# A transformer layer on one Trainium2 core: front work two sequences ahead, the FIR stage by channel halves, query blocks in the order of their use

## The chip, the cores and the metric

The kernel is written by hand for one core of a Trainium2 chip: TensorE (PE), VectorE (DVE), ScalarE (ACT), GpSimd (POOL) and SyncE (SP), which here only issues DMAs. Each engine runs its own instruction list in order and waits on semaphores. Each fp32 product shows as two matmul instructions, each with its weight load (PEld); a transpose of 128x128 shows as one. The metric is the device time of one launch in microseconds.

## The reference

Sixteen sequences of 512 image tokens and 32 text tokens, 256 channels, fp32.

```
h = einsum('bhid,oi,od->bho', x, weighted_sum, weight)      # x: 16 x 512 x 256 x 4
h = concatenate([h, txt], axis=1)                           # 16 x 544 x 256
h = h + attn(layernorm(h))
h = h + ffn(layernorm(h))
```

`attn` takes q, k, v = silu(causal convolution of 4 taps over h @ W), beta = sigmoid(h @ b_w), a delta rule in chunks of 32 tokens over 4 heads (with the inverse of a lower triangle), and three causal FIR filters of v for each channel: short (3 taps), long (31) and wide (64). A gate made of their statistics and of h mixes short, long, wide, the delta output and v. `ffn` is latent attention of 16 heads with rotated queries (half of each head's 64 dimensions) and a causal softmax, then a mixture of 8 experts, the best 2 of each token, and one shared expert.

## The kernel before

Tokens lie in five tiles, four of 128 and the last of 32. There are three stages, and each ends for all 16 sequences before the next one begins.

**First pass.** `body(i)` runs, for each engine, an order written by the planner `placed()`: 42 groups (`DELTA`, 0 to 41), each holding a piece of the delta rule of sequence i and, behind it, pieces of the front work of sequence i+1. A group of tile t holds a step of the state chain ("chunk", L935, L942) and steps of the inverse of tile t+1 (L877, L884, L894, L904, L909); groups 32 to 39 hold the chunks of tile 3 and the 32x32 inverse of the last tile, groups 40 and 41 the last tile's chunk. The front work is, in order: "turn" (x transposed on PE, L806, copied to `xT` by ACT), "project" (tokens to channels, L817), "mean" and "squares" (layer norm), "recip" (DVE; its last step loads ACT's Silu table), "qkv" (L837), "conv" on DVE, "beta" (L844), "bturn" (L850) and "short" on DVE. "turned" pieces (L862) turn q, k, v and short back to tokens; "root" is a square root on ACT (L1451). `put(engine, n, own, ...)` places a piece in group n; `own` = 1 says that it belongs to the next sequence. Before sequence 0, `FRONT` runs its front work alone. `xT` and `z` share their space, as do `xs` and what lies ahead of it. SP issues in one order: x of sequence i+2, 8 rows of the tap table `TZD` (L669), v to `VD` and `FT`, short to `FT`, h and its norm, the delta output.

**FIR stage.** `V` holds windows of 64 tokens in halves of 128 rows: 8 sequences x 9 windows x 256 channels. For each channel one product (L986) multiplies its 128x128 Toeplitz matrix, of which a slice of 16 channels is one load of taps into a ring of four (L691), with 72 columns, and ACT (L1522) and DVE (L1896) in turn copy groups of up to 6 channels from PSUM back into `V`. Two rounds of 8 sequences: load V (L708, L710, rows of 1 KB), 256 channels, store to `FT` (L720, L722, from 64 partitions). The arena that V lies in is that of the first pass.

**Second pass.** For each sequence `attention(i)` and `rest(i)`. In attention PE makes 8 query blocks m of two heads each (L1119), ACT copies them (L1580) into a ring of two, PE makes the swapped product (L1130), DVE rotates (L2026 to L2030). Then 26 units of score products (`UNITS`, L1150, PSUM banks 0 and 1 or 2 and 3 by turns): unit n's scores, DVE's masking minimum and its maximum (`top`, L2043 and L2050), ACT's exponentials (`soften`, L1603), transposes (L1184) copied by DVE (L2056) or ACT (L1617), products with v (L1195). Unit n+2's scores are made ahead of unit n's transposes. The output of tile t, `heads_out(t)` (L2069), frees PSUM bank 6 for the next tile's first product with v.

Of the kernel before, what the change touches and what calls it, by code (L numbers as in the profile page):

```python
# [31 lines left out]
BATCH = 8  # L32
# [3 lines left out]
PER_BANK = 6  # L36
# [37 lines left out]
SLOTS = turned_slots()  # L74
TURN = (4, 5, 7)
# [36 lines left out]
def placed():  # L112


    pe, act, dve = ([[] for _ in DELTA] for _ in range(3))
# [4 lines left out]
    for n, (t, what) in ((0, (0, "s")), (1, (1, "k")), (2, (1, "q")), (3, (1, "v")), (4, (1, "s")), (5, (2, "s")),  # L120
# [13 lines left out]
    for n in range(2 * 8):  # L134
        put(pe, 4 + n * 9 // 16, 1, "project", n // 8, n % 8)
        put(act, 4 + n * 9 // 16, 1, "project", n // 8, n % 8)
    put(pe, 14, 1, "mean")
    put(dve, 15, 1, "mean")
    put(act, 16, 1, "mean")
    put(pe, 17, 1, "squares")  # L140
    put(act, 17, 1, "squares")
    for k in range(4):
        put(dve, 18 + k, 1, "recip", k)
    put(act, 21, 1, "recip", 3)
    for n in range(6):
        for a in range(2):
            put(pe, 21 + 2 * n + a, 1, "qkv", n, a)
            put(act, 21 + 2 * n + a, 1, "qkv", n, a)
            for j in (2 * a, 2 * a + 1):
                put(dve, 23 + 2 * n + a, 1, "conv", n, j)  # L150
        put(act, 25 + 2 * n, 1, "conv", n, CONV - 1)
    for a in range(2):
        put(pe, 33 + a, 1, "beta", a)
    put(act, 36, 1, "beta", 1)
    put(pe, 37, 1, "bturn")
    put(act, 37, 1, "bturn")
    for n in range(2 * FIRS[0]):
        put(dve, 35 + n, 1, "short", n // 2, n % 2)
# [4 lines left out]
FRONT = [[part[1:] for group in engine for part in group if part[0]] for engine in PLACED]  # L163


def schedule(engine, front):

    order = []
    for n, group in enumerate(DELTA):
        order += [("delta",) + part for part in group]  # L170
        order += [part for part in PLACED[engine][n] if front or not part[0]]
    return order
# [67 lines left out]
def build(nc, x, txt, consts, tokw, tokws, wqn, wlat, weights, out, nseq=B):  # L240
    ctx = ExitStack()
    with ctx:
# [98 lines left out]
        V = view(take(BATCH * NWIN * C), BATCH * NWIN * C, "p (w c) -> p w c", c=C)  # L341
# [173 lines left out]
        lw_out = signal("lw_out", 0)  # L515
# [88 lines left out]
        ON_PE, ON_ACT_A, ON_DVE = (schedule(engine, True) for engine in range(3))  # L604
        LAST_PE, LAST_ACT, LAST_DVE = (schedule(engine, False) for engine in range(3))
# [6 lines left out]
        for g0 in range(0, C, GROUP):  # L612
# [11 lines left out]
        def _(sp):  # L624
# [25 lines left out]

            sp.sem_inc(d_out.sem, d_out.start)
# [6 lines left out]
            for b in range(KB):  # L658
                sp.dma_start(WRD[P * b:P * b + P], wr[:, b, :, :]).then_inc(wr_out.sem, 16)
            store_h(0)  # L660
            sp.wait_ge(wr_out.sem, 16 * KB)
            sp.wait_ge(*xT_ps(0, 9))
            load_x(1)
            for i in range(nseq):
# [10 lines left out]
                if i + 1 < nseq:  # L675
                    store_h(i + 1)
                sp.wait_ge(*o_done(i, T))
# [3 lines left out]
            sp.wait_ge(tz_out.sem, nseq * 8 * 16)  # L681
            sp.wait_ge(v_out.sem, nseq * 64)
            sp.wait_ge(*s_out(nseq, 0))
            sp.wait_ge(*d_out(nseq, 0))
            sp.wait_ge(h_out.sem, nseq * 16)
            sp.wait_ge(hn_out.sem, nseq * 16)
            sp.wait_ge(pad_out.sem, 16 * 2 * (nseq // 4))

            def load_taps(n):
                g = n % (C // GROUP)  # L690
                sp.dma_start(TZ[:, n % RING].rearrange("p c m -> p (c m)"),  # L691
                             TZD[:, GROUP * g:GROUP * g + GROUP].rearrange("p c f m -> p (c f m)")).then_inc(tz_in[n % RING].sem, 16)

# [1736 lines left out]
```

## Time and profile before

| | us |
|---|---|
| median of 3 runs (6507.15 to 6514.8) | 6512.4 |
| the profiled execution's own time | 6499.07 |
| its span, first to last instruction | 6497.3 |
| PE busy in the span | 5604.7 |
| DVE busy | 3500.0 |
| ACT busy | 2422.2 |

PE is the busiest engine. A stage is best read by windows of time: the busy time of each engine in each, the clock that TensorE was granted in it (1.00 is 2.4 GHz, 0.50 is 1.2 GHz), and the share of the time that the 16 DMA engines were busy.

### The profile page before, as it was taken

What the parts mean: (1) busy time and instruction counts of PE and PEld (TensorE: products, weight loads), DVE (VectorE), ACT (ScalarE), POOL (GpSimd) and SP (SyncE); (2) the same over time, 40 slices, a digit from 0 to 9 for tenths busy, and PEclk for the clock granted to TensorE, in tenths of its full rate; (3) what the DMA queues carried; (4) which work ended last, traced back from release to release, by engine and by line L of the source; (5) the groups of instructions that cost most, each with busy time, mean ns of one, the idle gap of its engine ahead of it and who ended that gap; (6) DMA issues with size and microseconds to landing.
All of it is one profiled execution on the core that took longest, in us unless ns stands there. A gap on an engine that the chain in (4) does not pass through costs nothing.

```text
span 6497.3 us, 95998 instructions
## 1 busy us (share of the span) xinstructions
PE 5604.7 (86%) x38488; PEld 4386.6 (68%) x38488; DVE 3500.0 (54%) x6361; ACT 2422.2 (37%) x6323; POOL 1324.2 (20%) x1031
## 2 busy tenths in 40 slices
PE   3999999999999865369889988988998998898898
PEld 2777877778777765347667666756766665676676
DVE  4445544455544510255665667567566666656654
ACT  2555555555555510022332333233233334323323
POOL 0000000000000000141441343244144324414422
PEclk7999989999889955579999999989989899899998
DMA  2111111111111146400000000000000000000000
GB/s 107 61 41 58 41 45 61 41 58 41 41 61 31 38 152 197 111 21 28 9 20 28 25 8 25 28 8 22 28 25 8 25 25 11 22 28 18 11 28 4
DMA packets 190570, 267.29 MB, mean 41 GB/s; under 512 B 76560, under 2 KB 158736, under 8 KB 185392
## 3 DMA queue, kind: packets, MB, share of 16 engines
q1 hardware_dynamic: 190128, 261.14, 12.4%
q8 instruction: 308, 5.05, 0.3%
q14 instruction: 134, 1.10, 0.1%
HBM read 178.93 MB, written 98.96 MB: 43 GB/s over the span
## 4 chain that ended last, share of the span: by engine, by line
PE 74%; DVE 14%; ACT 5%; issue 3%; SPq 2%; POOL 1%; DMA 1%; POOLq 0%; DVEq 0%; ACTq 0%
PE PS L1264 7%; PE PS L909 4%; PE PS L1150 4%; PE PS L1327 4%; PE PS L1119 4%; PE PS L894 3%; PE PS L986 3%; PE PS L817 3%; DVE arena L2050 3%; PE PS L1184 3%; PE PS L1195 3%; PE PS L942 2%; PE PS L837 2%; PE PS L1034 2%; DVE arena L2056 2%
## 5 line engine op out<-in xcount | busy, mean ns | idle before, releaser
L1603 ACT ACTIVATE arena<-PS,arena 128x256 f32<-128x256 f32 (+4 forms) x1088 | 572.6, 545 | 511.1 <-DVE arena L2050 510.2
L2286 POOL TENSOR_SCALAR arena<-arena 128x100 f32<-128x100 f32 x17 | 8.3, 487 | 2743.3 <-DVE arena L2201 2740.8
L1150 PE MATMUL PS<-arena 64*128 64x256 f32 (+3 forms) x2048 | 420.3, 523 | 116.9 <-ACT arena L1603 68.6
L1861 DVE TENSOR_TENSOR arena<-arena,PS 128x512 f32<-128x512 f32 (+1 forms) x320 | 193.6, 605 | 531.8 <-PE PS L909 530.7
L1184 PEld LDWEIGHTS PS<-cst,arena 128*128 128x128 f32 (+1 forms) x2880 | 325.7, 146 | 199.8 <-issue 147.4
L2050 DVE TENSOR_REDUCE arena<-PS 128x2 f32<-128x1024 f32 (+4 forms) x416 | 443.1, 1065 | 14.4
L1184 PE MATMUL PS<-cst,arena 128*128 128x128 f32 (+1 forms) x2880 | 401.4, 289 | 54.5 <-ACT arena L1603 31.7
L1667 ACT ACTIVATE arena<-PS 128x272 f32<-128x272 f32 x288 | 114.3, 397 | 731.0 <-PE PS L1264 731.0
L2056 DVE COPY arena<-PS 128x512 f32<-128x512 f32 (+1 forms) x544 | 347.0, 681 | 20.5 <-PE PS L1184 17.8
L1264 PE MATMUL PS<-arena,w_wg 128*128 128x272 f32 x1152 | 335.1, 416 | 0.0
L1327 PE MATMUL PS<-arena,w_wd 128*128 128x272 f32 x1152 | 332.1, 415 | 0.5 <-DVE arena L2147 0.5
L1195 PE MATMUL PS<-arena 128*32 128x128 f32 x5760 | 245.1, 289 | 97.1 <-DVE arena L2069 92.3
L2043 DVE TENSOR_TENSOR PS<-PS,cst 128x256 f32<-128x256 f32 (+2 forms) x352 | 193.5, 550 | 248.0 <-PE PS L1150 247.4
L986 PE MATMUL PS<-arena 128*128 128x72 f32 x1024 | 219.0, 406 | 119.7 <-DMA arena<-VD 119.7
L1264 PE MATMUL PS<-arena,w_wu 128*128 128x272 f32 x1152 | 321.0, 402 | 0.0
L909 PE MATMUL PS<-arena 128*128 128x128 f32 (+1 forms) x2560 | 309.5, 265 | 12.2 <-ACT arena L1466 12.2
L894 PE MATMUL PS<-arena 128*128 128x128 f32 (+1 forms) x2560 | 307.0, 264 | 9.7 <-ACT arena L1462 9.7
L1150 PEld LDWEIGHTS PS<-arena 64*128 64x128 f32 x2048 | 176.7, 215 | 201.2 <-ACT arena L1603 92.8
L909 PEld LDWEIGHTS PS<-arena 128*128 128x128 f32 (+1 forms) x2560 | 276.2, 179 | 42.2 <-ACT arena L1466 24.9
L894 PEld LDWEIGHTS PS<-arena 128*128 128x128 f32 (+1 forms) x2560 | 278.4, 178 | 35.3 <-issue 27.4
L986 PEld LDWEIGHTS PS<-arena 128*128 128x128 f32 x1024 | 218.6, 333 | 120.2 <-DMA arena<-VD 120.2
L2270 POOL TENSOR_TENSOR arena<-arena 128x640 f32<-128x640 f32 (+9 forms) x400 | 292.5, 731 | 31.3
(269 smaller groups left out, 12090.5 us busy)
## 6 DMA issues: line engine op xcount, KB each, us to landing
arena<-FT SPq DMA_DIRECT2D x17, 2560.0 KB, 9.2
FT<-arena SPq DMA_DIRECT2D x80, 512.0 KB, 3.8
arena<-x SPq DMA_DIRECT2D x16, 2048.0 KB, 7.6
arena<-TZD SPq DMA_DIRECT2D x32, 1024.0 KB, 4.8
TZD<-WRD SPq DMA_DIRECT2D x128, 128.0 KB, 4.8
arena<-VD SPq DMA_DIRECT2D x16, 640.0 KB, 9.3
arena<-hnD SPq DMA_DIRECT2D x17, 544.0 KB, 3.6
hD<-arena SPq DMA_DIRECT2D x16, 544.0 KB, 3.6
```

Source lines behind the costliest of these rows:

```text
L894: last = mm(PS[0:n, 4, P * hh:P * hh + n], XT[0:n, hh, 0:n], X[0:n, hh, 0:n], start=True, stop=True)
L909: last = mm(PS[0:n, 6, P * hh:P * hh + n], X[0:n, hh, 0:n], R[0:n, hh, 0:n], start=True, stop=True)
L986: last = mm(PS[:, n % 8, BATCH * NWIN * (c - c0):BATCH * NWIN * (c - c0 + 1)], TZ[:, (half * (C // GROUP) + c // GROUP) % RING, c % GROUP, ...
L1150: last = mm(PS[:, 2 * (n % 2) + e, w * r:w * r + w], qT[rows, m, tok(t)], kz[rows, 0:w], start=True, stop=True)
L1184: last = tr(PS[0:NT[k] if t == 4 else P, bank, P * s:P * s + P], src, ident)
L1195: last = mm(PS[NOPE * s:NOPE * s + NOPE, 6, P * b:P * b + P], vt[0:n_k, k, :], prT[0:n_k, q % 6, P * s:P * s + P], start=k == 0, stop=k == ...
L1264: last = mm(PS[:, bank, 0:HALF], w[:, e, b, :], xn[:, b, cols(a)], start=b == 0, stop=b == KB - 1)
L1327: last = mm(PS[:, 6 + m, 0:HALF], wd[:, e, P * m:P * m + P], gu[:, (n - 1) % 2, :], start=e == MOE[0], stop=e == MOE[-1])
L1603: last = A(dst, src, ACT.Exp, bias=nmax[:, t % 2, at:at + 1], accum_out=rsum[:, t % 2, at:at + 1])
L2050: RED(dst, row, AX.X, ALU.max, negate=True).then_inc(max_done.sem, 1)
L2056: CP(prT[0:n_k, q % 6, :], PS[0:n_k, TURN[q % 3], :]).then_inc(pT_v.sem, 1)
L2270: TT(q3[:, :, 0:w], q3[:, :, 0:w], q3[:, :, w:2 * w], ALU.add).then_inc(st_level.sem, 1)
```

## The change

Three edits, independent of each other. First pass: turns and projections belong to the sequence after the next (`ahead` 2) and stand in groups 34 to 36 and 37 to 41; six projections remain in groups 0 to 8 of the next body; all else of the front work stands earlier by about four groups and "qkv" is spread by 2.5 groups a block. The prologue runs sequence 0's front and then sequence 1's turns and 10 projections. FIR stage: `V` holds all 16 sequences of 128 channels, 144 columns to a product, groups of 3 channels to a bank, rows of 512 bytes; seven V loads are issued in the last sequence; each slice of taps is loaded once instead of twice. Attention: query blocks in the order 0, 4, 1, 5, 2, 6, 3, 7; unit 0's scores, maximum and exponentials between them; units 1 and 2 after unit 0's transposes; `heads_out` one unit earlier.

```diff
-BATCH = 8
+CW = C // 2
+EARLY_V = 7
-PER_BANK = 6
+PER_BANK = 3
+QORDER = (0, 4, 1, 5, 2, 6, 3, 7)
+def query_bank(n):
+    return 2 * (n % 2) if n < 4 else 2
...
+    for n in range(2 * 8):
+        at = (37, 37, 38, 38, 39, 39, 40, 40, 41, 41, 0, 1, 2, 4, 6, 8)[n]
+        put(pe, at, 2 if at > 8 else 1, "project", n // 8, n % 8)
+        put(act, at, 2 if at > 8 else 1, "project", n // 8, n % 8)
+    put(pe, 10, 1, "mean")
+    put(dve, 11, 1, "mean")
+    put(act, 12, 1, "mean")
+    put(pe, 13, 1, "squares")
+    put(act, 13, 1, "squares")
+    for k in range(4):
+        put(dve, 14 + k, 1, "recip", k)
+    put(act, 17, 1, "recip", 3)
+    for n in range(6):
+        at = [17 + 5 * (2 * n + a) // 4 for a in range(2)]
+        for a in range(2):
+            put(pe, at[a], 1, "qkv", n, a)
+            put(act, at[a], 1, "qkv", n, a)
+            for j in (2 * a, 2 * a + 1):
+                put(dve, at[a] + 2, 1, "conv", n, j)
+        put(act, at[1] + 3, 1, "conv", n, CONV - 1)
+    for a in range(2):
+        put(pe, 31 + a, 1, "beta", a)
+    put(act, 33, 1, "beta", 1)
+    put(pe, 34, 1, "bturn")
+    put(act, 34, 1, "bturn")
     for k in range(9):
-        put(pe, min(k // 2, 3), 1, "turn", k)
-        put(act, min(k // 2, 3), 1, "turn", k)
+        put(pe, 34 + k // 3, 2, "turn", k)
+        put(act, 34 + k // 3, 2, "turn", k)
     for n in range(2 * FIRS[0]):
-        put(dve, 35 + n, 1, "short", n // 2, n % 2)
+        put(dve, 34 + n, 1, "short", n // 2, n % 2)
...
-        V = view(take(BATCH * NWIN * C), BATCH * NWIN * C, "p (w c) -> p w c", c=C)
+        V = view(take(B * NWIN * CW), B * NWIN * CW, "p (w c) -> p w c", c=CW)
...
+            sp.wait_ge(*xT_ps(0, 9))
+            load_x(1)
             store_h(0)
             sp.wait_ge(wr_out.sem, 16 * KB)
-            sp.wait_ge(*xT_ps(0, 9))
-            load_x(1)
...
+                if i + 1 == nseq:
+                    sp.wait_ge(v_out.sem, nseq * 64)
+                    sp.wait_ge(pad_out.sem, 16 * 2 * (nseq // 4))
+                    sp.wait_ge(*conv_done(i, 6))
+                    for early in range(EARLY_V):
+                        load_v(0, early)
                 sp.wait_ge(*o_done(i, T))
                 both(FT[i, :, 3, :], dtok, d_out.sem)
...
+            for s in range(EARLY_V, nseq):
+                load_v(0, s)
+            sp.wait_ge(tz_out.sem, nseq * 8 * 16)
+            sp.wait_ge(*d_out(nseq, 0))
+            for n in range(ntaps + RING):
+                load_taps(n)
+            sp.wait_ge(*evictions(0, ngroup - 1))
+            sp.wait_ge(*evictions(0, ngroup - 2))
+            for s in range(nseq):
+                store_lw(0, s)
+            for s in range(nseq):
+                sp.wait_ge(*lw_out[s // 4](1, 0))
+                load_v(1, s)
+            for n in range(ntaps + RING, 2 * ntaps):
+                load_taps(n)
...
+            for q, ahead in ((0, 2), (0, 1), (1, 2)):
+                for part in front_parts(0, ahead):
+                    front(q, *part)
+            for i in range(nseq):
+                body(i, ORDER[0][min(2, nseq - 1 - i)])
...
-                            pe.wait_ge(*q_done(i, m - 1))
+                            pe.wait_ge(*q_done(i, m - 1 if m < 4 else m))
...
-                                last = mm(PS[:, 2 * (m % 2) + a, 0:HALF], wq[:, b, P * m:P * m + P], x1[:, b, cols(a)],
+                                last = mm(PS[:, query_bank(m) + a, 0:HALF], wq[:, b, P * QORDER[m]:P * QORDER[m] + P], x1[:, b, cols(a)],
...
+                    if m == 5:
+                        pe.wait_ge(*qT_done(i, 4))
+                        scores(i, 0)
+                pe.wait_ge(*qT_done(i, QB - 1))
...
+                    if n == 0:
+                        pe.wait_ge(*qT_done(i, QB))
+                        scores(i, 1)
+                        scores(i, 2)
...
+                    if m == 6:
+                        soften(i, 0)
...
+                    if m == 4:
+                        top(i, 0)
...
-                    if n - 2 in LAST:
-                        heads_out(LAST.index(n - 2))
+                    if n - 1 in LAST:
+                        heads_out(LAST.index(n - 1))
```

## Rows read from the trace of the kernel before

**Rows 1.** The page's slices, 40 of 162 us: PE busy, granted clock, in tenths.

```profile
PE   3999999999999865369889988988998998898898
...
PEclk7999989999889955579999999989989899899998
```

**Rows 2.** Windows, first pass: busy PE, PEld, DVE, ACT, POOL; clock; DMA share; GB/s.

```profile
291.50:404.50 113.00, 107.65 (x780) 90.11 (x779) 59.71 (x130) 61.54 (x150) 0.00 (x0) 1.00 0.17 54
404.50:428.00 23.50, 21.86 (x125) 17.82 (x125) 9.14 (x23) 10.20 (x27) 0.00 (x0) 0.51 0.07 24
```

**Rows 3.** Timeline of PE: start, us, line, out<-in, count, idle before with releaser.

```profile
287.31 2.08 PE L877 MATMUL PS<-arena 64*128 64x256 f32 x8
...
358.90 0.66 PE L904 MATMUL PS<-cst,arena 128*128 128x128 f32 x4 [0.69 <-ACT arena L1466]
...
425.68 1.91 PE L806 MATMUL PS<-cst,arena 128*128 128x128 f32 x8
...
430.90 1.13 PE L806 MATMUL PS<-cst,arena 128*128 128x128 f32 x8
...
2198.51 2.08 PE L877 MATMUL PS<-arena 64*128 64x256 f32 x8
```

**Rows 4.** Groups of PE instructions by line in one body, 287.31 to 423.19 us.

```profile
L817 PE MATMUL PS<-arena,tokwT 128*128 128x512 f32 x32 | 15.2, 593 | 0.0
...
L806 PE MATMUL PS<-cst,arena 128*128 128x128 f32 x32 | 5.3, 317 | 0.0
```

**Rows 5.** Timeline of ACT, first pass.

```profile
362.55 1.28 ACT L1496 ACT_TABLE_LOAD   x1
```

**Rows 6.** Windows of the last tile and the FIR stage; columns as in rows 2.

```profile
2292.00:2317.60 25.60, 21.56 (x147) 17.64 (x144) 3.81 (x11) 7.23 (x25) 0.00 (x0) 0.51 0.00 1
2317.60:2360.40 42.80, 0.01 (x1) 0.01 (x1) 0.00 (x0) 0.00 (x0) 0.00 (x0) 0.50 0.98 332
2360.40:2469.90 109.50, 109.49 (x512) 109.29 (x512) 12.92 (x23) 11.91 (x24) 0.00 (x0) 0.50 0.43 144
2469.90:2546.40 76.50, 0.04 (x1) 0.04 (x1) 0.46 (x1) 0.00 (x0) 0.00 (x0) 0.50 0.92 254
...
2655.90:2711.90 56.00, 0.00 (x0) 0.00 (x0) 4.14 (x8) 0.32 (x2) 0.00 (x0) 0.50 0.86 217
```

**Rows 7.** Timeline of PE, first products behind the FIR stage.

```profile
2760.19 3.85 PE L1034 MATMUL PS<-arena,w_g 128*128 128x272 f32 x8
...
2765.08 2.10 PE L1034 MATMUL PS<-arena,w_g 128*128 128x272 f32 x8
```

**Rows 8.** Timeline of DVE in the FIR stage.

```profile
2461.39 0.61 DVE L1896 COPY arena<-PS 128x432 f32<-128x432 f32 x1 [4.66 <-PE PS L986]
```

**Rows 9.** DMA queue 1 in 307.5:311.5 (taps), 2518:2544 (V), 2472:2514 (stores): packets, MB, share.

```profile
q1 hardware_dynamic: 3606, 0.89, 108.5%
...
q1 hardware_dynamic: 9021, 8.99, 108.0%
...
q1 hardware_dynamic: 9008, 9.45, 90.8%
```

**Rows 10.** Attention of the second sequence: timeline of PE and DVE, waits for L2069.

```profile
3097.96 1.23 DVE L2043 TENSOR_TENSOR PS<-PS,cst 128x1024 f32<-128x1024 f32 x1 [0.94 <-PE PS L1150]
3099.22 1.22 DVE L2050 TENSOR_REDUCE arena<-PS 128x8 f32<-128x1024 f32 x1
...
3103.44 2.08 PE L1150 MATMUL PS<-arena 64*128 64x256 f32 x8 [4.63 <-ACT arena L1603]
...
3113.98 0.65 PE L1195 MATMUL PS<-arena 128*32 128x128 f32 x16
...
3119.03 1.08 PE L1195 MATMUL PS<-arena 128*32 128x128 f32 x16 [2.32 <-DVE arena L2069]
...
DVE arena L2069: 92.3, 48
...
3113.65 1.29 DVE L2056 COPY arena<-PS 128x512 f32<-128x512 f32 x2
```

More of the change, by code:

```diff
@@ L166, in schedule, with front_parts @@
-def schedule(engine, front):
+def front_parts(engine, ahead):
+    return [part[1:] for group in PLACED[engine] for part in group if part[0] == ahead]
+def schedule(engine, ahead):
     order = []
@@ L170, in schedule @@
         order += [("delta",) + part for part in group]
-        order += [part for part in PLACED[engine][n] if front or not part[0]]
+        order += [part for part in PLACED[engine][n] if part[0] <= ahead]
     return order
@@ L611, in build @@
         groups = []
-        for g0 in range(0, C, GROUP):
+        for g0 in range(0, CW, GROUP):
             for c0 in range(g0, g0 + GROUP, PER_BANK):
@@ L683, in _, with load_taps @@
-            sp.wait_ge(*s_out(nseq, 0))
-            sp.wait_ge(*d_out(nseq, 0))
+            ntaps = CW // GROUP
+            def load_taps(n):
+                if n >= RING:
+                    done = n - RING
+                    last = max(g for g in range(ngroup) if groups[g][0] < GROUP * (done % ntaps + 1))
+                    sp.wait_ge(fir_ps.sem, done // ntaps * ngroup + last + 1)
+                sp.dma_start(TZ[:, n % RING].rearrange("p c m -> p (c m)"),
+                             TZD[:, GROUP * n:GROUP * n + GROUP].rearrange("p c f m -> p (c f m)")).then_inc(tz_in[n % RING].sem, 16)
@@ L685, in _ @@
             sp.wait_ge(h_out.sem, nseq * 16)
             sp.wait_ge(hn_out.sem, nseq * 16)
[L687 to L692, printed above, removed]
-            ntaps = C // GROUP
-            def taps(n0, n1):
-                for n in range(n0, n1):
-                    if n >= RING:
-                        done = n - RING
-                        last = max(g for g in range(ngroup) if groups[g][0] < GROUP * (done % ntaps + 1))
-                        sp.wait_ge(fir_ps.sem, done // ntaps * ngroup + last + 1)
-                    load_taps(n)
@@ L727, in load_f @@
+            for s in range(nseq):
[3 more added lines that the diff above has]
+                load_taps(n)
+            sp.wait_ge(*evictions(1, ngroup - 1))
+            sp.wait_ge(*evictions(1, ngroup - 2))
+            for s in range(nseq):
+                store_lw(1, s)
+            for q in range(2):
+                sp.wait_ge(*lw_out[q](2, 0))
             def load_f(i):
@@ L742, in _ @@
             load_hb(0)
+            for q in range(2, 4):
+                sp.wait_ge(*lw_out[q](2, 0))
             def refill(j):
@@ L1509, in _ @@
             prepare_a(ACT.Sqrt)
-            for part in FRONT[1]:
-                front(0, *part)
-            for i in range(nseq - 1):
-                body(i, ON_ACT_A)
-            body(nseq - 1, LAST_ACT)
+            for q, ahead in ((0, 2), (0, 1), (1, 2)):
+                for part in front_parts(1, ahead):
+                    front(q, *part)
+            for i in range(nseq):
+                body(i, ORDER[1][min(2, nseq - 1 - i)])
             def window(half, g):
@@ L1882, in body @@
                         front(i + what, *k)
-            for part in FRONT[2]:
-                front(0, *part)
-            for i in range(nseq - 1):
-                body(i, ON_DVE)
-            body(nseq - 1, LAST_DVE)
+            for q, ahead in ((0, 2), (0, 1), (1, 2)):
+                for part in front_parts(2, ahead):
+                    front(q, *part)
+            for i in range(nseq):
+                body(i, ORDER[2][min(2, nseq - 1 - i)])
             def window(half, g):
```

237 lines of the change are left out of this document (99 added, 138 removed).

## The prediction

> **What bounds the kernel now.** I read the page's slices first [rows 1]. PE is busy at nine tenths almost everywhere, with one hole in the middle, slices 14 to 17, where PE falls to three to six tenths and the granted clock is at 5 tenths, the lower of its two levels (1.2 GHz against 2.4). So there are three stages to price: the first pass up to the hole, the hole (the FIR stage, which ends last through DMA and PE), and the second pass.
>
> First pass. The windows of one sequence [rows 2] show 113.0 us at the full clock with PE busy 107.65, and then 23.5 us at 0.51 with PE busy 21.86. So PE is the bound in both, and in the second it works at half speed. What runs there is the last tile, whose inverses are products of 32x32, and the start of the next body: eight transposes of x take 1.91 us in it and 1.13 us just behind it [rows 3]. A body lasts 136.5 us, from one L877 at 287.31 to another 14 bodies later at 2198.51.
>
> FIR stage, by windows [rows 6]: 42.8 us without PE while V and taps are loaded, 109.5 of products, 76.5 in which the results are stored and V loaded again, another 109.5 like the first, and 56.0 of stores and the first load of F. All of it at 0.50. Sum 394.
>
> Second pass. In attention PE waits 4.63 us for the first exponentials and 92.3 us in all (48 waits, three in each sequence, 5.8 us per sequence) for the head output of DVE, L2069 [rows 10].
>
> **Part A, the order of the first pass.** Nothing is removed or added in PE work: 8 turns of x and the text turn, and 16 projections, cost 5.3 and 15.2 us per sequence [rows 4]. All turns and 10 projections (9.5 us) move two sequences ahead into groups 34 to 41, some 14.5 us of wide work beside the narrow products; the rest of the front moves four groups earlier. If the clock holds there, the 21.86 us of PE work shrink. The ratio is 1.13/1.91 = 0.59 for eight instructions with their tail and 0.5 for the pitch alone; I take 0.56, so 12.2 us. PE work per body is then 107.65 + 12.2 = 119.9 us.
>
> What is idle then: before, 5.35 us in the fast part. Typical is the 0.69 us ahead of L904, waiting for ACT's copy of X, which any front piece behind it covers [rows 3]. After the change the heavy groups 3, 5, 11 and 12 have only a turned pair as cover (about 0.4 us left in each) and 21 and 26 none (0.7 each), and a wait of about 1.2 us at a tile's start stays once: about 5 us again. New are stalls in groups 33 and 34: the beta sigmoid, its table load, bturn, the next table load and three copies of turns stand in one line on ACT, 1.28 us per table load [rows 5] and 0.6 per copy, and turn 2 waits for copy 0 with the next inverse queued behind it on PE. I take 2.5 us. Also, "recip" now comes in group 17 and loads the Silu table, while the root of tile 4 stays in group 18: two more automatic table loads per sequence, 2.6 us of ACT, which is busy 61.5 of 113 us here [rows 2]; with PE work behind them I cost them at 1 us (2.6 without that cover). Together 8.7 us idle: body 128.6 instead of 136.5, or 7.9 us x 15 bodies = 119. The prologue must now also turn and project sequence 1: 14.5 us less what its waits hide, some of it at the lower clock; I take 15. SP's queue: x(i+2) is asked for at the start of body i+1 and needed in group 34, so 100 us of cover; the d stores and h stores keep their order. **A = 104 us.** Bounds: 5 us idle and ratio 0.5 give 123.6 per body, 183 us; the clock falling as before gives about 0.
>
> **Part B, FIR by channel halves.** V now holds all 16 sequences for 128 channels. (1) Start: 7 of 16 V loads are sent during the last sequence, behind its own v store and conv_done, with x and z dead and DMA nearly idle there [rows 6]. After the last d store 9 remain: 9 x 1152 = 10368 packets of 512 bytes. The trace has none of 512: 256-byte ones take 4.0 x 16 x 1.085 / 3606 = 19.2 ns, 1 KB ones 26 x 16 x 1.08 / 9021 = 49.8 [rows 9]. On the line between them 512 bytes take 29.4 ns, 19 us on 16 engines. With 2 us for the stores ahead, 2 to land and 3 for the first taps: 25 us instead of 42.8, saves 17.8. (2) Products: 512 instructions of 72 columns in 109.5 us are 0.214 us each, which is the pitch of weight loads (L986 busy the same on PE and PEld). After the change 256 per half, of 144 columns. The 272-column ones pass at 2.10/8 at full clock and 3.85/8 at (mostly) half [rows 7], so the slope is 2 cycles a column: 144 columns are 0.12 or 0.24 us. The clock is the question: with 72 columns it stayed at 0.50 for 109 us, whereas with 272 columns it rose within some 5 us, and 128-column work of the first pass runs at 1.00 [rows 2, 7]. 144 is nearer to those, so I take 5 us slow and the rest fast: 33.3 us a half, 76.2 saved, twice: 152.4. The evictions hide beside it: 0.61 us for 432 elements on DVE [rows 8], two groups on two engines per 1.44 us. Taps too: 16 channels take 3.84 us of PE and 1 MB, 3 us at the rate of the V loads (8.99 MB in 26 us) [rows 9]; four ring slots. Without that cover 0.3 us more per MB. (3) Stores between the halves: 17408 packets of 512 bytes. The 1 KB ones take 42 x 16 x 0.908 / 9008 = 67.7 ns [rows 9]; scaled as above, 40 ns, 44 us, as before. V again: 18432 x 29.4 / 16 = 34 us instead of 30. So 76.5 becomes 81: -4.5. (4) The end: as before, 0. **B = 165.** Bounds: clock at half throughout, 55 less; packets at 49.8 and 67.7 ns whatever their size, 100 less.
>
> By the Trainium skill's page "DMA: Bandwidth & Descriptors" (first table) line rate holds from 512 bytes up, so halving 1 KB rows would cost nothing beyond bytes; by it V again would take 27 us, not 34, and the sum be 15 us better. No row here has that size.
>
> **Part C, attention.** The same products in another order. Unit 0 needs blocks 0, 4, 1, 5, which now come first; its scores run at m = 5 in banks 0 and 1, since blocks from 4 on use bank 2 alone. That costs PE about 0.2 us a block (copy of m-1 before product m). DVE's first minimum and maximum (1.23 + 1.22 us) and ACT's eight exponentials (2.9 us, from 3100.44 to 3103.4) [rows 10] now stand ahead of the last blocks, so block 7's copy and rotation end 2.3 us later, and scores 1 with them; but unit 0 is then done, and what followed the exponentials of unit 1 follows them 1 to 2 us earlier. I take 1.5 us. The head output moves one unit earlier. For tile 0 its y is ready when L1195 ends, at 3114.6, and DVE has then just done its copies (3114.9) and waits for the next scores, so it costs nothing there and PE's wait of 2.32 us before 3119.03 goes; of the other two waits (1.1 and 2.3) about 0.8 each, as the copies of the transposes end that much earlier only. 3.8 us. (1.5 + 3.8) x 16: **C = 85.** Bounds: 0 (DVE then waits for y with a maximum queued behind) and (2.5 + 5.8) x 16 = 133.
>
> **Sum.** 104 + 165 + 85 = 354. The profiled execution took 6499.1 us (span 6497.3), 13 below the median of the runs, 6512.4. 6499 - 354 = 6145, and with the 13: 6158, say 6160.
>
> **Rivals.** (1) The FIR stage stays at 0.50, as for 72 columns: 6160 + 55 = 6215. For: both halves start from the lower level. Chance 0.18. (2) Packets cost the same at 512 bytes as at 1 KB: stores 74 us instead of 44, twice, loads 57 and 32 instead of 34 and 19: +96, 6256. Against: 256 bytes at 19.2 ns. 0.10. (3) The change doesn't do what it says: the clock falls in the last tile all the same, since three of its groups are filled with transposes. Then A is near 0 and the time about 6260. Against: in rows 3 the clock rises in the midst of turns (1.91 us for eight at 425.68, 1.13 at 430.90). 0.14. The Trainium skill says in "TensorE: Matmul & The Clock Gate", part 4, that transposes do not count as busy for the clock in the same way; by that rule groups 34 to 36 would fall, and this rival come true; the rows speak rather against it. (4) Slower: the turns stall in the last tile. To eat 354 us in 15 bodies it takes 23.6 us each, 2.6 per turn; a copy takes 0.6 and a table load 1.28, so only if each turn waited for two of each. From there the time would be above 6512, say 6530. 0.03. (5) No gain in C, the head output blocking DVE: 6245, 0.08. The forecast itself: 0.47, its own range 6100 to 6220.
>
> **Range and signs.** Low end: A at 150 and C at 120, 6080. High end: 6275, which takes in rivals 1, 2, 3 and 5 one at a time. 0.2% of this kernel is 13 us, about what a measurement can tell from no change. Only rival 4, and several at once, reach it: faster 0.96, same 0.01, slower 0.03.
>
> **What would show it.** A: granted clock 1.00 through the last tile in bodies 0 to 13, still falling in 14 and 15; bodies of 126 to 131 us; two more table loads. B: about 25 us from the last state product to the first FIR product, L986's 256 instructions per half in 31 to 36 us at clock 1.00, 78 to 84 us between the halves. C: the waits for L2069 down from 92 to below 40 us. I am wrong if FIR halves take 61 us, stores take 70, or bodies stay above 132.

## The result and the profile after

The changed kernel takes 6266.8 us (median of 4 runs, 6257.1 to 6271.2), the one before 6513.6 beside it (6507.2 to 6515.2): ratio 0.962, 95% interval 0.960 to 0.964. It is 247 us faster where I forecast 354. The time lies in my range, near its upper end, but of the three terms one had the wrong sign, one was 0.6 of what I made it, and one was more than twice. The profiled execution (span 6269.4 us) gives the stages: the first pass ends 32.6 us later than before (2350.0 against 2317.4 us), the FIR stage takes 304.5 us instead of 394.3, the second pass 170.6 us less.

The page's slices of the changed kernel, 40 of 157 us (busy PE, granted clock, in tenths), against [rows 1]: the hole is one slice shorter and its clock is no longer 5 throughout.

```profile
PE   3999999999999984449899898989989998998998
...
PEclk7999999999999986669999999999999999999999
```

Windows of the changed kernel, first pass (columns as in [rows 2]): tiles 0 to 3 of a body, its last tile, and the last tile of the body before.

```profile
720.45:819.85 99.40, 91.55 (x666) 78.69 (x665) 55.65 (x119) 56.29 (x130) 0.00 (x0) 1.00 0.21 65
819.85:862.46 42.61, 39.71 (x237) 27.34 (x236) 13.28 (x34) 18.32 (x48) 0.00 (x0) 0.72 0.01 4
683.73:720.45 36.72, 33.18 (x236) 23.04 (x235) 13.27 (x34) 18.24 (x48) 0.00 (x0) 0.91 0.02 5
```

The same cut of the kernel before:

```profile
287.31:394.72 107.41, 103.14 (x712) 86.79 (x711) 53.33 (x116) 57.26 (x136) 0.00 (x0) 0.98 0.19 62
394.72:423.19 28.47, 25.75 (x190) 20.52 (x189) 15.52 (x37) 14.11 (x40) 0.00 (x0) 0.68 0.00 1
```

Tiles 0 to 3 are 8.0 us shorter, the last tile is 8.3 or 14.1 us longer. The clock there is better (0.91 or 0.72 against 0.68), but not 1.00 in any body. What the last tile waits for now, from PE and ACT in that same tile:

```profile
687.43 0.71 PE L964 MATMUL PS<-arena 128*128 128x128 f32 x4 [0.28 <-ACT arena L1524]
690.36 0.76 PE L879 MATMUL PS<-cst,arena 128*128 128x128 f32 x5 [2.21 <-ACT arena L1451]
691.53 1.57 PE L835 MATMUL PS<-cst,arena 128*128 128x128 f32 x8 [0.41 <-ACT arena L1455]
693.44 1.13 PE L835 MATMUL PS<-cst,arena 128*128 128x128 f32 x4 [0.34 <-ACT arena L1419]
```

```profile
688.38 1.28 ACT L1451 ACT_TABLE_LOAD   x1
...
691.40 1.28 ACT L1530 ACT_TABLE_LOAD   x1
```

L879 is beta's turn, which waits for the sigmoid behind its table load; L835 are the turns of x.

FIR stage of the changed kernel, the five windows that answer to [rows 6]:

```profile
2350.10:2375.10 25.00, 0.00 (x0) 0.00 (x0) 0.35 (x1) 0.00 (x0) 0.00 (x0) 0.50 1.05 292
2375.10:2438.50 63.40, 63.31 (x256) 53.30 (x256) 14.05 (x24) 14.51 (x24) 0.00 (x0) 0.97 0.45 160
2438.50:2527.20 88.70, 0.03 (x1) 0.03 (x1) 0.39 (x1) 0.08 (x1) 0.00 (x0) 0.51 0.90 219
2527.20:2590.50 63.30, 63.30 (x256) 53.54 (x256) 14.03 (x23) 14.46 (x24) 0.00 (x0) 0.96 0.20 67
2590.50:2654.60 64.10, 0.02 (x1) 0.00 (x0) 4.09 (x8) 1.63 (x3) 0.00 (x0) 0.52 0.78 196
```

The reader should see two things side by side in the second row: the clock is 0.97, as forecast, and the 256 instructions take 63.4 us, not 33. Each takes 0.247 us.

Second pass. The waits for VectorE's head output (92.3 us, 48 times, in [rows 10]) are gone from the chain of waits altogether. What is left of DVE ahead of the same product is 5.5 us for the copy of the turned block:

```profile
PE PS L1227 <- DVE arena L2093: 5.5, 32, 0.2
```

### The profile page after: what moved, and what is told of

It reads as the page before. It is cut to its first block, busy times and chain, and to the rows that moved or that the text cites. A ratio compares the mean times of both kernels' runs of the same rounds, so it can differ in the third digit from the quotient of the medians.

```text
span 6269.4 us, 95073 instructions
## 1 busy us (share of the span) xinstructions
PE 5403.0 (86%) x37976; PEld 4161.1 (66%) x37976; DVE 3500.2 (56%) x6361; ACT 2468.9 (39%) x6353; POOL 1326.7 (21%) x1031
## 4 chain that ended last, share of the span: by engine, by line
PE 71%; DVE 15%; ACT 8%; SPq 2%; issue 2%; POOL 1%; DMA 1%; POOLq 0%; ACTq 0%; DVEq 0%
PE PS L1298 7%; PE PS L938 4%; PE PS L1361 4%; PE PS L846 4%; PE PS L1133 4%; PE PS L1216 4%; PE PS L923 3%; DVE arena L2067 3%; PE PS L1227 3%; PE PS L866 2%; PE PS L971 2%; PE PS L1170 2%; PE PS L1063 2%; ACT arena L1622 2%; PE PS L1015 2%
## 5 line engine op out<-in xcount | busy, mean ns | idle before, releaser
L1133 PE MATMUL PS<-arena 64*128 64x256 f32 (+3 forms) x2048 | 391.4, 491 | 100.3 <-ACT arena L1622 77.3
L1701 ACT ACTIVATE arena<-PS 128x272 f32<-128x272 f32 x288 | 114.4, 397 | 724.0 <-PE PS L1298 724.0
L938 PEld LDWEIGHTS PS<-arena 128*128 128x128 f32 (+1 forms) x2560 | 276.4, 179 | 54.5 <-ACT arena L1500 33.5
L2329 POOL TENSOR_TENSOR arena<-arena 128x100 f32<-128x100 f32 x17 | 278.0, 16353 | 2.8 <-POOL arena L2326 0.4
L1298 PEld LDWEIGHTS PS<-arena,w_wg 128*128 128x128 f32 x1152 | 227.5, 199 | 56.1 <-issue 7.0
L1170 PE MATMUL PS<-arena,w_wq 128*128 128x272 f32 x1024 | 259.6, 399 | 2.8 <-ACT arena L1637 2.8
```

Of the source, the lines that this page charges most:

```text
L938: last = mm(PS[0:n, 6, P * hh:P * hh + n], X[0:n, hh, 0:n], R[0:n, hh, 0:n], start=True, stop=True)
L1133: last = mm(PS[:, 2 * (n % 2) + e, w * r:w * r + w], qT[rows, m, tok(t)], kz[rows, 0:w], start=True, stop=True)
L1170: last = mm(PS[:, query_bank(m) + a, 0:HALF], wq[:, b, P * QORDER[m]:P * QORDER[m] + P], x1[:, b, cols(a)], start=b == 0, stop=b == KB - 1)
L1298: last = mm(PS[:, bank, 0:HALF], w[:, e, b, :], xn[:, b, cols(a)], start=b == 0, stop=b == KB - 1)
L2329: TT(st4[:, :, 1, :], ms.rearrange("p (g h) -> p g h", h=GH), powers[:, 0:1].to_broadcast([P, 100]).rearrange("p (g h) -> p g h", h=GH), A ...
```

## The experiments

| kernel | median, us | ratio to before | 95% interval |
|---|---|---|---|
| part A alone | 6541.4 | 1.0043 | 1.0031 to 1.0056 |
| part B alone | 6414.6 | 0.985 | 0.984 to 0.986 |
| part C alone | 6327.5 | 0.972 | 0.970 to 0.973 |
| B and C, without A | 6236.8 | 0.958 | 0.957 to 0.959 |
| heads_out one unit earlier alone | 6358.8 | 0.976 | 0.975 to 0.978 |
| A mended | 6260.7 | 0.961 | 0.960 to 0.962 |
| A milder | 6181.5 | 0.949 | 0.948 to 0.950 |
| A milder, no projections ahead | 6176.6 | 0.949 | 0.947 to 0.950 |
| A milder, turns as products | 6305.2 | 0.968 | 0.966 to 0.970 |
| A milder, V packed | 6125.1 | 0.940 | 0.939 to 0.942 |
| that, one table load less | 6124.7 | 0.940 | 0.938 to 0.942 |

The FIR operand at four steps was run once, for its profile.

**The parts, one at a time.** The edits are the parts of the diff shown above: A the placement, the three schedules and the prologue; B everything of V, the taps and FT; C the query order, the scores moved up, and heads_out.

Part A alone:

> The kernel before with part A alone (order of the first pass). Theory 1, the stages of the changed kernel add up: its first pass was 33 us longer than before (bodies 137.6 us on average instead of 136.6, prologue 20 us longer), so about 6547 us, slower by 0.5%, FIR stage 394 and second pass 3785 us as before. Theory 2, the forecast was right about A and the other two parts spoil it (by another placement of the arena or other transfers): bodies near 129 us, 6410 us. What tells: the distance between starts of bodies, and the clock in the last tile.

Part B alone:

> The kernel before with part B alone (FIR by channel halves). Theory 1, stages add up: from the last state product to the second pass 304.5 us instead of 394.3, so 90 us faster, about 6424 us; 256 instructions of 144 columns take 63.4 us per half. Theory 2: in the changed kernel the clock or the queues stood otherwise when the stage began (its first pass ended otherwise), and alone the part gives the forecast 165 us: 33 us per half, 6349 us.

Part C alone:

> The kernel before with part C alone (attention order and heads_out one unit earlier). Theory 1, all that the second pass gained (170.6 us, 3785 to 3615) is this part: 6343 us, half-clock time in the second pass falling from 710 to about 464 us. Theory 2, this part is worth the forecast 85 us, and the rest came from how the FIR stage hands over: 6428 us.

B and C:

> The changed kernel without part A. Theory 1, stages add up: 33 us faster than the changed kernel, about 6235 us (ratio to before 0.957). Theory 2, part A helps in sum and the bodies were only longer for another reason: 6267 us or more.

Measured against 6513.2 us before: A +28, B -99, C -186, B and C -276, all three -247. Theory 1 is the nearer in all four, 2 to 16 us off: the parts add up to within 10 us (28 - 99 - 186 = -257), A is a loss both alone and on top of the others (30 us), and neither B nor C owes its size to another part.

**The operand's step in the FIR.** In the changed kernel, with `ROW`, `STEPS` and `FOURS` three views of spare SBUF:

```
-                                  TZ[...], V[:, :, c],
+                                  TZ[...], operand(half, c),
+        def operand(half, c):
+            if c < CW // 2:
+                return FOURS[:, :, 0] if half else ROW
+            return V[:, :, c] if half else STEPS[:, :, 0]
```

> The changed kernel, in whose FIR products the moving operand is not V but a spare stretch of SBUF of the same 144 columns (so the FIR results are not the reference's), read at four steps between elements, 64 channels each: half 0 first 4 bytes, then 32 bytes; half 1 first 16 bytes, then V itself at 512 bytes. Theory 1, the long step costs TensorE its rate: 0.12 to 0.13 us per instruction at 4 bytes, 0.246 at 512, and the other two show where it begins. Theory 2, the pitch of 0.246 us is set by the weight load of 128 rows and the product one after the other, or by evictions or taps: all four quarters stay near 0.246.

Windows of this kernel, FIR products alone (busy PE, PEld; clock; DMA share; GB/s), in order of time the steps of 4 bytes, 32 bytes, 16 bytes twice, 512 bytes:

```profile
2381.00:2391.00 10.00, 10.00 (x83) 10.00 (x82) 0.99 0.64 215
2396.00:2406.00 10.00, 10.00 (x40) 7.97 (x40) 1.00 0.48 178
2522.00:2532.00 10.00, 10.00 (x40) 8.10 (x40) 1.00 0.32 107
2534.00:2544.00 10.00, 10.00 (x40) 8.11 (x40) 1.00 0.50 184
2565.00:2575.00 10.00, 10.00 (x43) 8.39 (x42) 1.00 0.00 0
```

The counts take in products that reach over a window's edge. From start to start in the trace a product takes 0.123 us at a step of 4 bytes, my forecast, and 0.260, 0.256 and 0.246 us at 32, 16 and 512 bytes. The clock is the same and the DMA traffic no worse. Theory 1 holds, and beyond 16 bytes a longer step costs nothing more. The first products of each half, still at 0.50, take 0.240 us at 4 bytes and 0.257 at 16: the higher clock halves the time only where the columns lie side by side. The Trainium skill has the reason in "SBUF — State Buffer", section "Door 1: The DMA port swizzle": memory is read in lines of 16 bytes, and full rate needs at least two hits per line. This case's trace agrees: 4 bytes full rate, 16 bytes half; no run here has 8.

**V packed.** From the milder A, below:

```
+                c = GROUP * (n % 8) + 0
+                A(PK[:, n % 3, 0:8, :], V[:, :, c:c + 8].rearrange("p w c -> p c w"), ACT.Copy)...
+                c = GROUP * (n % 8) + 8
+                CP(PK[:, n % 3, 8:16, :].rearrange("p c w -> p w c"), V[:, :, c:c + 8])...
-                                  TZ[...], V[:, :, c],
+                                  TZ[...], PK[:, (half * (CW // GROUP) + c // GROUP) % 3, c % GROUP, :],
```

> The milder form of part A (a_late) with a copy of V ahead of the FIR products: ScalarE and VectorE each copy 8 of every 16 channels into a spare stretch of SBUF (three of 2304 words), in which the 144 columns of a channel lie side by side; the products read that. Theory 1 (the step of 512 bytes sets the pitch): 0.12 us per instruction, 31 to 36 us per half instead of 63, less about 3 us per half ahead of the first product: 6130 us. Theory 2: the copies and the evictions, 16 copies of 1152 elements and 48 evictions on each engine, take longer than the products (over 33 us per half and engine), and the half takes 45 us or more: 6150 us or above.

Windows: start, first half, between, second half.

```profile
2265.50:2290.70 25.20, 0.00 (x0) 0.00 (x0) 2.83 (x4) 2.44 (x2) 0.00 (x0) 0.50 1.04 292
2290.70:2324.20 33.50, 33.48 (x256) 33.26 (x256) 19.02 (x29) 27.07 (x31) 0.00 (x0) 0.94 0.84 300
2324.20:2414.70 90.50, 0.00 (x0) 0.02 (x1) 2.70 (x4) 2.57 (x3) 0.00 (x0) 0.52 0.88 215
2414.70:2449.30 34.60, 34.58 (x256) 34.37 (x256) 19.16 (x29) 27.14 (x31) 0.00 (x0) 0.91 0.36 122
```

The halves take 33.5 and 34.6 us where I had forecast 33.3, and the kernel is 56 us faster than without the copies. The operand's step was the whole error of that term.

**heads_out alone.** One line on VectorE:

```
-                    if n - 2 in LAST:
-                        heads_out(LAST.index(n - 2))
+                    if n - 1 in LAST:
+                        heads_out(LAST.index(n - 1))
```

> The kernel before with nothing but heads_out one unit earlier on VectorE. Forecast: 3.8 us per sequence, 61 us, 6452 us. Theory 2, since part C alone measured 186 us where 85 were forecast: the removed wait is worth the whole 5.8 us of waiting per sequence and shortens what is at the lower clock behind it, 8 to 9 us per sequence, 135 us, 6380 us. Theory 3: the query order and the early scores carry the surplus, and this edit gives 60 us or less.

Fifteen sequences of the second pass, from the first query product of the first to that of the last: before, this kernel, and part C alone.

```profile
2842.72:6290.03 3447.31, 3077.28 (x21616) 2273.01 (x21615) 2155.19 (x3570) 1164.35 (x3225) 1223.19 (x960) 0.92 0.06 20
```

```profile
2846.23:6157.42 3311.19, 3020.05 (x21617) 2244.80 (x21615) 2155.59 (x3571) 1163.63 (x3225) 1223.77 (x960) 0.94 0.06 21
```

```profile
2840.45:6126.95 3286.50, 2995.23 (x21617) 2217.28 (x21615) 2151.64 (x3570) 1157.43 (x3225) 1223.94 (x960) 0.95 0.06 21
```

PE's idle time (length less busy) is 370.0, 291.1 and 291.3 us; its busy time 3077, 3020 and 2995 for the same instructions. So heads_out took away 79 us of waiting, 5.3 per sequence, and 57 us of *busy* time, 3.8 per sequence: the granted clock rose from 0.92 to 0.94 of full, and the time at 0.50 in these stretches, worked out from the traces, fell from 566 to 430 us. Of the 3.8 us, 2.1 lie in attention and 1.7 in the work behind it, which the edit does not touch; there the time at 0.50 went from 22.3 to 18.2 us per sequence. A single sequence need not show the gain: in the second one of before the clock is down for 6.8 us from 3101.7 and for 3.4 us from 3118.8, in the wait of 2.32 us before 3119.03 [rows 10]; with heads_out earlier it is down once, for 10.2 us from 3095.3. Theory 2 was right in kind, 155 us where it said 135.

The query order and the early scores are worth 31 us (6358.8 less 6327.5), and none of it lies in attention: with them attention takes 114.4 us per sequence instead of 113.6, and the untouched work behind it 104.7 instead of 107.1, with 13.0 us at 0.50 instead of 18.2. What lets the clock stay up there is not shown. The waits in attention only changed places, as these rows show (total us, times, longest), first heads_out alone, then part C alone: the one for VectorE's rotation before the first scores went from 46.1 to 20.7 us, those for the exponentials and for a query copy grew, and the three sum to 115.7 and 117.2.

```profile
PE PS L1150 <- ACT arena L1603: 66.7, 16, 4.6
PE PS L1150 <- DVE arena L2030: 46.1, 16, 2.9
PE PS L1130 <- ACT arena L1580: 2.9, 16, 0.2
```

```profile
PE PS L1112 <- ACT arena L1601: 77.2, 16, 4.8
PE PS L1112 <- DVE arena L2062: 20.7, 16, 1.3
PE PS L1160 <- ACT arena L1616: 19.3, 16, 1.2
```

**Part A, mended and milder.** Mended: beta's turn and the turns of x one and two groups later, k and q of tile 4 one group earlier, and eight projections ahead instead of ten.

```
-                         (15, (4, "k")), (16, (4, "q")), ...
+                         (14, (4, "k")), (15, (4, "q")), ...
-        at = (37, 37, 38, 38, 39, 39, 40, 40, 41, 41, 0, 1, 2, 4, 6, 8)[n]
+        at = (39, 39, 39, 40, 40, 40, 41, 41, 0, 1, 2, 3, 4, 5, 6, 8)[n]
-    put(pe, 34, 1, "bturn")
+    put(pe, 35, 1, "bturn")
-        put(pe, 34 + k // 3, 2, "turn", k)
+        put(pe, 36 + k // 3, 2, "turn", k)
```

> The changed kernel with four placements moved: beta's turn in group 35 instead of 34, the turns of x in 36 to 38, the projections from 39, and k and q of tile 4 in groups 14 and 15, so that the last root stands ahead of the Silu table load. Theory 1, part A loses by what stands around the two table loads (3 us idle on TensorE, and the lower clock that follows, 7 to 24 us long): about 4 us per body less, 60 us, 6205 us, and below the version without part A (6237). Theory 2, part A loses because the middle tiles have lost their cover and the narrow products hardly shrink with the clock: at most 1 us per body, 6250 to 6265 us.

Milder: mean to beta's turn in the groups of before, turns in 37 to 39, four projections ahead.

```
+        at = (40, 40, 41, 41, 0, 1, 2, 3, 4, 5, 6, 7, 8, 9, 10, 11)[n]
+    put(pe, 14, 1, "mean")
...
+    put(pe, 37, 1, "bturn")
+        put(pe, 37 + k // 3, 2, "turn", k)
```

> The changed kernel with part A in a milder form: everything from the mean to beta's turn stands in the groups of before (14 to 37), the turns of x two sequences ahead in 37 to 39, four projections in 40 and 41, twelve in the next body's groups 0 to 11. No extra table loads in the middle. Theory 1 (stalls and table loads): the stall around beta's turn stays, that around the roots goes; bodies about 134 us, 6215 us. Theory 2 (lost cover): cover in tiles 0 to 3 is nearly that of before, so the middle part is as before, less the turns; the last tile grows by 8 us of wide work; bodies 136 to 137 us, 6240 us.

The milder form takes 6181.5 us, 55 less than without part A and 85 less than with it as it was; the mended one only 6 less. Means over 13 bodies (the second to the fourteenth), worked out from the traces; idle is PE's, low clock the time at 0.50:

| | tiles 0 to 3 | last tile | body | idle | low clock | first body starts |
|---|---|---|---|---|---|---|
| before | 107.8 | 28.8 | 136.6 | 7.0 | 24.7 | 149.4 |
| changed | 99.4 | 38.6 | 138.0 | 10.6 | 13.4 | 169.2 |
| mended | 99.7 | 37.2 | 136.9 | 10.4 | 12.3 | 168.9 |
| milder | 98.0 | 34.6 | 132.5 | 7.2 | 12.6 | 161.8 |
| milder, no projections ahead | 100.4 | 31.8 | 132.3 | 7.3 | 13.1 | 160.3 |
| milder, turns as products | 98.0 | 41.9 | 139.9 | 6.9 | 10.8 | 181.4 |

The mended kernel has three table loads per body instead of five, yet tile 2, in which the other two stood, is as long as in the changed kernel (27.9 us): table loads with PE work behind them cost nothing. Its last tile is 1.4 us shorter, but two projections of about 1 us fewer stand in it. The stall was moved and not taken away: the wait of 2.21 us at beta's turn is gone, and a transpose of the last tile's inverse, L933, now waits 2.45 us for ScalarE, so that the idle time of the last tile is 3.9 us against 3.3.

```profile
685.74 0.27 PE L933 MATMUL PS<-cst,arena 32*32 32x32 f32 x4 [2.45 <-ACT arena L1500]
```

The time, 6261 us, is that of theory 2 (6250 to 6265), but this run does not tell what the stall costs.

The milder form came out below both theories (6215 and 6240), the first of them the nearer. What the trace shows is this. Its tiles 0 to 3 are 1.4 us shorter than in the changed kernel although they hold 12 projections instead of 6, and its idle time is back at 7.2 us; of the 3.4 us that it lost, 2.9 were in tiles 0 to 3 and 0.5 in the last. One piece per group fills the waits for ACT's copies in tiles 0 and 1 (idle 1.2 us in both together against 3.4). Tile 2 is 26.2 us again instead of 27.9, of which 0.5 are idle time and 0.5 the lower clock, and the rest is other work in it; in the body below PE of the changed kernel waits 1.58 us there ahead of the first query, key and value product, L866, for the normalised input of DVE. So lost cover accounts for some 3 of the 5.5 us by which the changed body is longer; 2.1 us are busy time, which no run assigns, since the milder form also moves beta's turn, its stall and six projections.

```profile
639.90 1.18 PE L866 MATMUL PS<-arena,w_wqkv 128*128 128x272 f32 x4 [1.58 <-DVE arena L1804]
```

**What the projections and the turns do to the clock.** All 16 projections back in groups 0 to 12:

```
-        at = (40, 40, 41, 41, 0, 1, 2, 3, 4, 5, 6, 7, 8, 9, 10, 11)[n]
+        at = (0, 0, 1, 1, 2, 3, 4, 5, 6, 6, 7, 8, 9, 10, 11, 12)[n]
```

> The milder form of part A (a_late) with all 16 projections in groups 0 to 12 of the next body, so that nothing but the turns is moved into the last tile. Theory 1, wide products in the last tile bring the clock back to 1.00: without them it stays low for 18 us or more there, and the narrow work takes 2 to 3 us longer per body: 6215 us. Theory 2, the four projections only change places, and the waits for ScalarE that they cover in tiles 0 and 1 are worth as much: 6182 us within 10.

6176.6 us, no different from 6181.5 by their intervals, with 13.1 us at the lower clock against 12.6: theory 2. Where the four projections stand makes no difference. This kernel's front differs from that of before by little but the turns, which no longer stand in groups 0 to 3 but in the last tile: the body is 4.3 us shorter with the same idle time, and 11.6 us less of it are at 0.50.

Turns written as ordinary products:

```
-                            last = tr(PS[...], xs[...], ident)
+                            last = mm(PS[...], xs[...], ident, start=True, stop=True)
```

> The milder form of part A (a_late, 6182 us; 12.6 us per body at the lower clock, two thirds of the turns among it), with the 32 transposes of x written as ordinary products with the identity: two passes of 128 columns each instead of one. Theory 1, transposes let the clock fall: with products instead it stays at 1.00 in the last tile, under 6 us per body at the lower clock; 64 passes at 0.13 us against 32 turns of 0.21 us on average are 1.7 us more, and the narrow products around them gain about as much: 6170 to 6200 us. Theory 2, the clock falls because TensorE waits between narrow products whatever stands there: still 12 us or more per body at the lower clock, 64 passes cost 4 to 6 us more per body, 6250 us.

6305 us, and 10.8 us per body still at the lower clock: neither theory's number, nearer the second in what the clock does. The Trainium skill says in "TensorE: Matmul & The Clock Gate", part 4, that transposes do not count as busy for the clock in the same way. That they are the cause of the fall here is not borne out. The windows of one last tile of the milder kernel show why: before the fall, after it, and two stretches further on.

```profile
660.31:671.60 11.29, 10.12 (x110) 7.78 (x109) 9.50 (x23) 6.59 (x20) 0.00 (x0) 1.00 0.01 1
671.60:682.00 10.40, 9.12 (x50) 7.45 (x49) 3.39 (x7) 7.20 (x17) 0.00 (x0) 0.51 0.01 2
682.00:685.30 3.30, 3.12 (x28) 2.71 (x27) 0.00 (x0) 1.99 (x6) 0.00 (x0) 1.00 0.00 0
688.80:695.39 6.59, 6.44 (x33) 3.42 (x31) 2.00 (x4) 2.39 (x7) 0.00 (x0) 1.00 0.07 23
```

The clock falls at 671.6, in the tile's products of 32x32; the first turn comes at 675.8. In the kernel before it falls at 405.2 (tile from 394.7). In the changed one it falls, in each of the 13 bodies, inside the wait of 2.21 us or within 2 us of its end: at 825.3 (tile from 819.9, ahead of the turns), or at 692.2 (tile from 683.7), at the first turns, which are not ruled out there. The milder kernel has no such wait, and the clock falls all the same, some 9.5 to 11.5 us into the tile instead of 5 to 8.5. The turns of the milder kernel arrive in a stretch that is slow already, and 63% of them run at 0.50. What the experiment cost instead is the price of the form. Timeline of PE with turns as products, the first row at 0.50 and the second at 1.00:

```profile
713.32 5.94 PE L834 MATMUL PS<-cst,arena 128*128 128x128 f32 x24 [0.41 <-ACT arena L1454]
...
720.29 5.06 PE L834 MATMUL PS<-cst,arena 128*128 128x128 f32 x21
```

From start to start that is 0.233 us each at either clock: x is read at a step of 16 bytes here, and 1.8 ns for each of 128 columns is also the rate of the FIR's operand at 16 bytes (0.256 us for 144).

**One table load less, and the order of the packing copy.** In the packed version:

```
-                    A(halves(betaT), pair(0), ACT.Sigmoid)...
+                    A(halves(betaT), pair(0), ACT.Silu)...
-                A(PK[:, n % 3, 0:8, :], V[:, :, c:c + 8].rearrange("p w c -> p c w"), ACT.Copy)...
+                A(PK[:, n % 3, 0:8, :].rearrange("p c w -> p w c"), V[:, :, c:c + 8], ACT.Copy)...
```

> The version with the packed V (fir_packed, 6125 us) with two edits in different stages. First pass: beta goes through Silu instead of the sigmoid (so beta and the outputs are not the reference's), whose table is loaded already, so that the table load of 1.28 us in front of beta's turn is gone. Theory 1, the waits around that load are what lets the clock fall in the last tile: last tile 32 us instead of 34.5, under 8 us per body at the lower clock, bodies 130 us, about 6085 us. Theory 2, the clock falls because of the 11 us of narrow products ahead of it: the last tile is at most 1 us shorter, still 11 us or more at the lower clock, 6110 us. FIR stage: ScalarE copies V in VectorE's order of elements (runs of 8 read, single elements written) instead of single elements read 512 bytes apart. Theory 1, the order costs it: 1.2 us per copy instead of 2.2. Theory 2, the engine does: 2.2 us again.

No difference: 6124.7 us, body 132.5 instead of 132.4, last tile 34.2 instead of 34.4, 13.7 us at the lower clock instead of 12.1. The idle time of the last tile did fall, from 2.9 to 2.1 us, and nothing came of it. Theory 2 again: the waits around the table load do not make the clock fall. The copy on ScalarE takes as long in either order, so its 2.2 us is the engine's, not the order's. ScalarE in this kernel, then ScalarE and VectorE in the packed one, in the FIR stage, all for 1152 elements per partition:

```profile
L1573 ACT ACTIVATE arena<-arena 128x1152 f32<-128x1152 f32 x16 | 34.0, 2176 | 112.7 <-DMA arena<-VD 112.7
```

```profile
L1573 ACT ACTIVATE arena<-arena 128x1152 f32<-128x1152 f32 x16 | 35.0, 2211 | 112.1 <-DMA arena<-VD 112.1
L1964 DVE COPY arena<-arena 128x1152 f32<-128x1152 f32 x16 | 17.9, 1158 | 110.1 <-DMA arena<-VD 110.1
```

## Why the prediction was right and where it was wrong

**Part A: forecast -104, measured +28 alone, +30 with the others.** The mechanism was there in part: time at the lower clock fell from 24.7 to 13.4 us per body. The steps that failed, for a body of 138.0 us instead of 128.6:
- The ratio 0.56 for the last tile's own work. Without the projections, turns and front products that stand in the tile, PE works about 21.0 us in it before and 15.7 after, 0.75. I took the ratio from eight turns and from the pitch of wide products. The narrow ones, 32x32, take 45 ns each at 1.00 and 70 at 0.50 (0.64), and the clock was not held through the tile in any body. This is the largest miss, 4 us.
- The turns: about 6.8 us instead of 5.3, since many run at 0.50; the projections about 10.1 instead of 9.5. Together 2.1 us.
- Idle time: 10.6 us instead of 8.7. I had counted one wait of 0.4 to 0.7 per heavy group; the moved work had been covering more than that in tiles 0 to 2. The two extra table loads, costed at 1 us, cost nothing.
- The prologue: 20 us instead of 15 (169.2 against 149.4).

The first three make some 8 of the 9.4 us per body; the rest is not assigned. (The bound of 183 us for this part is 178 by its own terms, 12.9 x 15 less the prologue's 15.)

The milder form gave 85 us back: idle time for the larger part, 7 us of the prologue (161.8 us against 169.2), and busy time that is not assigned. What the stall at beta's turn costs is open, as no run takes it away and leaves the rest. Rival 3 ("the clock falls all the same") is the nearest, and even it put A at 0. Its reason, the transposes, is not borne out: written as products, they leave 10.8 us per body at the lower clock. The claim I would be wrong by, "bodies above 132", came true.

**Part B: forecast -165, measured -99.** The start took 25.0 us, as forecast. The clock rose 3.2 and 4.8 us after the first product of a half, where I had 5, and stayed, and rival 1 (it stays at 0.50) is out. But the halves took 63 us, and with that the sign of being wrong that I had named, "FIR halves take 61 us", came true as well. The term mis-sized is "144 columns are 0.12 or 0.24 us": the slope of 2 cycles a column came from operands that lie side by side [rows 7], and V's columns lie 512 bytes apart. The 72 columns at 0.214 us in [rows 6] had a step of 1 KB and did not show it: PE and the weight loads are busy alike there. That is 2 x 30 = 60 us, and the packed kernel gave them back: 33.5 and 34.6 us. Between the halves 88.7 us instead of 81, at the end 64.1 instead of 56: mostly the stores, 16 us in all. (By the windows of the stage B is worth 89.8 us and misses 76, which 60 and 16 make up; by the medians it is 99. The execution of before that was profiled took 13 us less than its median.) Timeline of SP:

```profile
2445.58 0.92 SPq L678 DMA_DIRECT2D FT<-arena  x1
2446.55 0.64 SPq L680 DMA_DIRECT2D FT<-arena  x1
2447.23 0.90 SPq L678 DMA_DIRECT2D FT<-arena  x1
2448.18 0.63 SPq L680 DMA_DIRECT2D FT<-arena  x1
```

A pair every 1.63 us, 32 pairs in 52 us where I had 44. SP is busy issuing without a pause, while the DMA engines are at 0.78: so I read the 64 stores as bound by their issue, not by their packets, a limit that I did not price; no run has fewer or larger stores of such rows. The loads of V, where the engines are full, carry packets of 512 bytes, 15748 in 27 us; by my own measure these take 32 ns (27 x 16 x 1.168 / 15748) against the 29.4 interpolated:

```profile
q1 hardware_dynamic: 15748, 7.84, 116.8%
```

That is 291 GB/s, where packets of 1 KB gave 8.99 MB in 26 us, 346 GB/s [rows 9]. By the Trainium skill's "DMA: Bandwidth & Descriptors", first table, line rate holds from 512 bytes; here the trace disagrees by a sixth, and it decides.

**Part C: forecast -85, measured -186.** Query order 1.5 us per sequence: 31/16 = 1.9, about right in size by luck: the waits in attention kept their sum, attention became no shorter, and the gain came at a better clock in the work behind it. heads_out 3.8 us per sequence: by the windows above 5.3 of waiting and 3.8 of slower work. All three waits went, where I let two of them give only 0.8 each. The slower work had no term at all: I priced the second pass at one speed, though [rows 1] shows slices of 8 in its clock, and with the three waits the time at 0.50 fell, in attention and behind it. Rival 5 (no gain) is out.

**Sum.** -104 - 165 - 85 against +28 - 99 - 186: errors of +132, +66 and -101. The median came within 107 us because C's error cancelled half of A's and B's. That is luck; the steps did not hold.

**Better than both.** The packed version with the milder A takes 6125.1 us (0.940 of before, 0.939 to 0.942), 142 less than the changed kernel.

## What to carry to other kernels

Before a product is costed by its columns, look at the step between them: rows measured on columns that lie side by side do not hold for an operand at a step of 16 bytes or more, whose pitch of 0.25 us for 144 columns was the same at either clock. Moving wide work under narrow work is worth what it covers there, less what it had covered where it stood; count the waits that it leaves bare. And waits on a busy TensorE can cost more than their length: taking three away per sequence gave 5.3 us of waiting and 3.8 us of slower work, nearly half of the latter in work that the edit does not touch.

## What was not expected of the hardware

- A moving operand of 144 fp32 columns passes in 0.123 us at full clock (0.240 at half) when its columns are 4 bytes apart, and in 0.246 to 0.260 us at 16, 32 or 512 bytes, where those at 16 and 512 bytes take as long at half clock. Products with the identity that read x at 16 bytes take 0.23 us at either clock.
- Copying 1152 fp32 elements per partition from SBUF to SBUF takes ScalarE 2.2 us and VectorE 1.16 us, with one of the two sides stepped; on ScalarE in either order.
- What remains open is what would hold the clock through the last tile. It fell in every form that was run, with and without the table load, with turns or with products: in or just behind the wait of 2.2 to 2.5 us where the tile has one, and otherwise later, among the tile's products of 32x32.
